# A selective scan on four engines: a quarter of the products with C on GpSimd, the sums of the softplus on TensorE

## The edit

In states 2, 5, 9 and 13 of each unit, GpSimd does the product with C (`cmul`), from a row of C loaded from DRAM, and no row is spread on TensorE. The three sums of the softplus (exp(-|x|) less its rounded part, ln, relu) become four products with the identity that TensorE adds up in the bank of `dt` (`sp_sum`); ScalarE copies the sum to `delta`. The rows of B and C are loaded one at a time into one ring of six. The scan that comes right after another one, with no product with C in between, is split in its two halves, each of which waits for its own factors only.

```
+    POOLED = (2, 5, 9, 13)
-    NB, ND, NH, AHEAD = 3, 4, 4, 3
-    Bs = ph.sb("Bs", [128, NB, 2, CS])
+    NR, ND, NH, AHEAD = 6, 4, 4, 3
+    rows = ph.sb("rows", [128, NR, CS])
...
             ph.put("sp_ln", u, h)
+            ph.put("sp_max", u, h)
             yield
+            yield from room()
+            ph.put("sp_sum", u, h)
             yield
-            ph.put("sp_max", u, h)
-            give(("dt", (u, h)), ("sp_max", k + 1))
             ph.put("du", u, h)
+            give(("dt", (u, h)), ("delta", k + 1))
...
+    def weigh(g):
+        if pooled(g):
+            ph.put("cmul", g)
+        else:
+            put_at("hc", g)
...
         ph.put("carry", g)
-        put_at("c_spread", g - 1)
+        spread_c(g - 1)                # nothing for a pooled state
         put_at("add", g - 2)
-        put_at("hc", g - 1)
+        weigh(g - 1)
         put_at("dbu", g + AHEAD)
...
 SyncE
-                    sy.dma_start(Bs[:, p % NB, :, 0:z], b_rows[u, n:n + 2, 0:z].unsqueeze(0).broadcast_to([128, 2, z])
+                    if i >= NR:
+                        before, g0 = row_users[i - NR]
+                        sy.wait_ge(S(before), upto(before, g0))
+                    sy.dma_start(rows[:, i % NR, 0:z], b_rows[u, n + (N if what == "cmul" else 0), 0:z].unsqueeze(0)
+                                 .broadcast_to([128, z])).then_inc(S(f"row_loaded{i % NR}"), 16)
...
 TensorE
+                elif kind == "sp_sum":
+                    p = taken("dt", key)[:, 0:z]
+                    pe.wait_ge(S("sp_ln"), k + 1)
+                    pe.wait_ge(S("sp_max"), k + 1)
+                    mm(p, ident, sp[:, 0, 0:z], True, False)
+                    mm(p, ident, sp[:, 1, 0:z], False, False).then_inc(S("sp_added"), 1)
+                    mm(p, ident, delta[:, u % 2, h, 0:z], False, False)
+                    mm(p, ident, du[:, u % 2, h, 0:z], False, True).then_inc(S(kind), 1)
...
                 elif kind == "add":
+                    if pooled(g):
+                        pe.wait_ge(S("cmul"), upto("cmul", g))
+                    else:
+                        pe.wait_ge(S("hc"), upto("hc", g))
...
 VectorE, scan
+                    if pooled(g - 2):
+                        first = g % 2
+                        v.wait_ge(S("exp"), 2 * g + 1)
+                        v.tensor_tensor_scan(part(H[:, g % NH, :], g, first), ...)
+                        v.wait_ge(S("exp"), 2 * g + 2)
+                        v.tensor_tensor_scan(part(H[:, g % NH, :], g, 1 - first), ...)
...
 ScalarE
+                elif kind == "du":
+                    s.wait_ge(S("sp_sum"), k + 1)
+                    s.activation(delta[:, u % 2, h, 0:z], taken("dt", key)[:, 0:z], ACT.Copy).then_inc(S("delta"), 1)
...
 GpSimd
-                    g.tensor_tensor(sp[:, 1, 0:z], sp[:, 0, 0:z], sp[:, 1, 0:z], ALU.subtract).then_inc(S("sp_rest"), 1)
...
-                    g.tensor_tensor(dl, dl, sp[:, 1, 0:z], ALU.add).then_inc(S("sp_added"), 1)
-                    g.tensor_tensor(dl, dl, rest, ALU.add).then_inc(S("delta"), 1)
...
+                elif kind == "cmul":
+                    g.wait_ge(S("scan"), i + 1)
+                    g.wait_ge(S("carry"), i + 1)
+                    g.wait_ge(S(f"row_loaded{q % NR}"), 16 * (q // NR + 1))
+                    g.tensor_tensor(inner(H[:, i % NH, :], i), inner(H[:, i % NH, :], i),
+                                    rows[:, q % NR, 0:z].unsqueeze(1).broadcast_to([128, 2, z]), ALU.mult).then_inc(S(kind), 1)
```

More of the change, by code:

```diff
@@ L156, in layer0 @@
     sp = ph.sb("sp", [128, 2, CS])
-    less1 = ph.sb("less1", [128, 1])
     sqf = sq[:, :, :].rearrange("p j c -> p (j c)")
@@ L161, in layer0 @@
     t1, szi = (zt[:, j, :].rearrange("p (j c) -> p j c", j=2) for j in range(2))
-    b_rows = nc.dram_tensor("a_brows", (80, N, CS), F32, kind="Internal").ap()
+    b_rows = nc.dram_tensor("a_brows", (80, 2 * N, CS), F32, kind="Internal").ap()
     pA = ph.ps("pA", [128, 3, 512])
@@ L200, in span, with factors, part @@
         return t[:, ::-1] if units[g // N][2] else t
-    def factors(g):
+    def factors(g, turned=True):
         at = 512 * (g % 2 + 1) - size(g) - 1
-        return span(pAf[:, at:at + 2 * size(g) + 2], g)
+        t = pAf[:, at:at + 2 * size(g) + 2]
+        return span(t, g) if turned else t
+    def part(t, g, h):
+        t = t[:, h * (size(g) + 1):(h + 1) * (size(g) + 1)]
+        return t[:, ::-1] if units[g // N][2] else t
     def inner(t, g):
@@ L410, in put_at, with pooled, last_spread, spread_c @@
             ph.put(kind, g)
+    def pooled(g):
+        return 0 <= g < G and g % N in POOLED
+    def last_spread(g):
+        while pooled(g):
+            g -= 1
+        return g
+    def weigh(g):
[3 more added lines that the diff above has]
+            put_at("hc", g)
+    def spread_c(g):
+        if not pooled(g):
+            put_at("c_spread", g)
+    def users(g):
+        return ([("cmul", g - 1)] if pooled(g - 1) else []) + ([("dbu", g + AHEAD)] if g + AHEAD < G else [])
+    row_users = [("dbu", g) for g in range(AHEAD)] + [user for g in range(G + 1) for user in users(g)]
+    loaded = [0]
+    def load_rows(done):
+        while loaded[0] < min(done + NR, len(row_users)):
+            kind, g = row_users[loaded[0]]
+            while ("b_store", (g // N,)) not in ph.rank:
+                crowded[0] = False
+                next(nxt)
+                further()
+            ph.put("row_load", loaded[0])
+            loaded[0] += 1
     def ready_for(u):
@@ L420, in layer0 @@
     banks[:] = [(signals, k) for signals, k in banks if k < 2]
-    for p in range(NB):
-        ph.put("b_load", p)
+    todo, nxt, used = [rest_of_front()], iter(()), 0
+    load_rows(0)
     ph.put("exp", 0)
@@ L425, in layer0 @@
         ph.put("dbu", g)
[L426 to L429, removed]
+        used += 1
+        load_rows(used)
     for g in range(G):
@@ L449, in layer0 @@
             ph.put("inject", u, n // 10)
[L450 to L457, removed]
+        used += len(users(g))
+        load_rows(used)
         crowded[0] = n in (8, 10)
@@ L465, in layer0 @@
             further()
-    ph.put("c_spread", G - 1)
+    spread_c(G - 1)
     ph.put("add", G - 2)
-    ph.put("hc", G - 1)
+    weigh(G - 1)
     ph.put("add", G - 1)
@@ L525, in _ @@
                     sy.wait_ge(S("dts"), u + 1)
[L526 to L529, removed]
-                    sy.wait_ge(S("b_stored"), 16 * (u + 1))
-                    if p >= NB:
-                        sy.wait_ge(S("dbu"), 2 * (p - NB) + 2)
-                    z = size(2 * p)
-                    sy.dma_start(Bs[:, p % NB, :, 0:z], b_rows[u, n:n + 2, 0:z].unsqueeze(0).broadcast_to([128, 2, z])
-                                 ).then_inc(S(f"b_loaded{p % NB}"), 16)
+                    sy.dma_start(b_rows[u, :, 0:z], fb[0:2 * N, 0:z]).then_inc(S("b_stored"), 16)
+                elif kind == "row_load":
+                    i = key[0]
+                    what, g = row_users[i]
+                    u, n = divmod(g, N)
+                    z = size(g)
+                    sy.wait_ge(S("b_stored"), 16 * (u + 1))
+                    if i >= NR:
[3 more added lines that the diff above has]
+                                 .broadcast_to([128, z])).then_inc(S(f"row_loaded{i % NR}"), 16)
         @block.tensor
@@ L643, in _ @@
                     mm(p[:, 0:z], w_dt[96:105, o + 2 * d, h * 128:(h + 1) * 128], fb[96:105, 0:z]).then_inc(S(kind), 1)
+                elif kind == "sp_sum":
+                    u, h = key
+                    z, k = CHUNK[units[u][3]][1], 2 * u + h
+                    p = taken("dt", key)[:, 0:z]
[5 more added lines that the diff above has]
+                    mm(p, ident, du[:, u % 2, h, 0:z], False, True).then_inc(S(kind), 1)
                 elif kind == "c_spread":
@@ L649, in _ @@
                     if g:
-                        pe.wait_ge(S("hc"), g)
+                        pe.wait_ge(S("hc"), upto("hc", last_spread(g - 1)))
                     else:
@@ L662, in _ @@
                         wait_lent(pe, 7)
-                    pe.wait_ge(S("hc"), g + 1)
+                    if pooled(g):
+                        pe.wait_ge(S("cmul"), upto("cmul", g))
+                    else:
+                        pe.wait_ge(S("hc"), upto("hc", g))
                     for h in range(2):
@@ L689, in _ @@
             v.memset(fb[96:105, :], 1.0).then_inc(S("padded"), 1)
-            v.memset(less1[:, :], -1.0).then_inc(S("padded"), 1)
             v.wait_ge(S("load"), 112)
@@ L711, in _ @@
             v.wait_ge(S("made"), 5 + 2 * 13 + 2)
-            v.wait_ge(S("padded"), 3)
+            v.wait_ge(S("padded"), 2)
             v.sem_inc(S("prepared"), 1)
@@ L746, in _ @@
                     v.wait_ge(S("joined"), g + 1)
-                    v.wait_ge(S("exp"), 2 * g + 2)
                     if g >= NH:
                         v.wait_ge(S("add"), g - NH + 1)
```

(45 more changed lines are left out.)

## The computation

```
delta = softplus(einsum(dts, dt_w) + dt_b)          # dts, B and C are projected from x
A = -exp(A_logs)
def step(h, (u, d, Bt, Ct)):
    h = h * exp(d[..., None] * A) + (d * u)[..., None] * Bt
    y = einsum('bkdn,bkn->bkd', h, Ct)              # sum over the 16 states n
y = y + Ds * u                                      # then summed over the four directions
```

## Baseline

| | |
|---|---|
| median of 3 runs | 10739.69 us (10725.65 to 10773.25) |
| profiled execution | 10733.76 us, span 10731.9 us |
| busy over the whole span | PE 84%, DVE 70%, ACT 56%, POOL 54% |
| VectorE in 3500 to 4000 us | 492.82 us busy |
| all scans (VectorE) | 1280 instructions, 2653.8 us |
| all products with B (GpSimd) | 1280 instructions, 2715.9 us |
| all products with C (VectorE) | 1280 instructions, 1394.9 us |

### One profiled run, no edit

The page is one execution under the profiler, slowest core; times in us unless marked ns, Lnnn a source line. Parts: engine busy times, 40 slices in busy tenths (PEclk is TensorE's granted clock), DMA queues, the critical chain, the costliest instruction groups (busy, mean ns, idle before and its releaser), DMA issues. The chain is left out here.

```text
span 10731.9 us, 163898 instructions
## 1 busy us (share of the span) xinstructions
PE 9032.5 (84%) x58878; PEld 4703.2 (44%) x58878; DVE 7541.3 (70%) x8522; ACT 6061.4 (56%) x12480; POOL 5841.6 (54%) x3881
## 2 busy tenths in 40 slices
PE   7888888988888777577688989989898998799997
PEld 3333333333333333466555555555555554433333
DVE  5999999999999998566566665555666564344442
ACT  4666667666676665111166666666666666333333
POOL 5888889888988887566433323322232331024441
PEclk9999999999999999788898999999999999899998
DMA  2222222222222222666500000000000000300004
GB/s 73 76 78 75 80 79 80 76 82 77 80 78 79 77 79 74 188 198 198 162 1 1 5 2 5 5 1 5 1 5 1 5 1 10 138 1 1 1 1 145
DMA packets 259098, 623.58 MB, mean 58 GB/s; under 512 B 26279, under 2 KB 114447, under 8 KB 255992
## 3 DMA queue, kind: packets, MB, share of 16 engines
q1 hardware_dynamic: 203672, 438.27, 12.7%
q0 software_dynamic: 51840, 169.91, 5.4%
q10 hardware_dynamic: 2784, 4.92, 0.1%
HBM read 572.09 MB, written 40.90 MB: 57 GB/s over the span
## 5 line engine op out<-in xcount | busy, mean ns | idle before, releaser
L978 POOL TENSOR_TENSOR a_dBu<-a_du,a_Bs 128x960 f32<-128x960 f32 (+1 forms) x1280 | 2715.9, 2146 | 221.2 <-DVE a_H L750 201.0
L750 DVE TENSOR_TENSOR_SCAN a_H<-a_pA,a_dBu 128x962 f32<-128x962 f32 (+1 forms) x1280 | 2653.8, 2073 | 107.2 <-ACT a_pA L919 55.7
L919 ACT ACTIVATE a_pA<-a_delta,a_al 128x480 f32<-128x480 f32 (+1 forms) x2560 | 1624.9, 639 | 1147.8 <-DVE a_H L750 1143.0
L541 PE MATMUL a_pY<-a_H,cst 128*128 128x480 f32 (+1 forms) x5120 | 2209.2, 553 | 34.5 <-ACT a_Y L936 34.5
L758 DVE TENSOR_TENSOR a_H<-a_H,a_pC 128x960 f32<-128x960 f32 (+1 forms) x1280 | 1394.9, 1090 | 80.3 <-PE a_pC L541 79.1
L541 PEld LDWEIGHTS a_pY<-a_H,cst 128*128 128x128 f32 x5120 | 973.4, 192 | 702.5 <-issue 536.6
L3433 POOL TENSOR_TENSOR e_P<-e_P 128x1024 f32<-128x1024 f32 (+1 forms) x240 | 454.7, 1920 | 954.7 <-ACT e_P L3404 950.2
L541 PE MATMUL a_pC<-a_stk,a_sel 96*128 96x480 bf16 (+1 forms) x1280 | 470.2, 367 | 515.4 <-DVE a_H L758 506.9
L1089 POOL DMA_INDIRECT b_gath<-b_tab,b_idx x648 | 614.2, 948 | 381.7 <-issue 175.6
L2459 POOL TENSOR_TENSOR c_KF<-c_KF,c_dg 128x1056 f32<-128x1056 f32 x192 | 386.3, 2013 | 677.3 <-DVE c_MX L2219 675.9
L3305 DVE TENSOR_REDUCE e_part<-e_slot 128x2 f32<-128x1024 f32 (+3 forms) x400 | 418.5, 1068 | 428.3 <-PE e_slot L3154 426.5
(11 more groups left out here) (481 smaller groups left out, 17664.3 us busy)
## 6 DMA issues: line engine op xcount, KB each, us to landing
a_Bs<-a_brows SPq DMA_DIRECT2D x512, 480.0 KB
a_Bs<-a_brows SPq DMA_DIRECT2D x128, 384.0 KB
d_W<-in_d_w SPq DMA_DIRECT2D x32, 1024.0 KB, 8.1
f_W<-in_f_w SPq DMA_DIRECT2D x32, 1024.0 KB, 7.8
b_tab<-b_TT SPq DMA_DIRECT2D x32, 576.0 KB
b_gath<-b_tab,b_idx POOLq DMA_INDIRECT x648
a_zt<-a_sz SPq DMA_DIRECT2D x36, 256.0 KB
a_sz<-a_zt SPq DMA_DIRECT2D x16, 480.0 KB
```

The costliest lines, as they stand in the source:

```text
L541: return pe.matmul(out, lhsT, rhs, start=start, stop=stop, skip_group_check=True)
L750: v.tensor_tensor_scan(span(H[:, g % NH, :], g), factors(g), span(dBu[:, g % ND, :], g), 0.0, ALU.mult, ALU.add).then_inc(S(kind), 1)
L919: s.activation(pA[:, k, at:at + z], delta[:, u % 2, h, 0:z], ACT.Exp, scale=al[:, o + 2 * d, h, n:n + 1]).then_inc(S(kind), 1)
L978: g.tensor_tensor(inner(dBu[:, i % ND, :], i), du[:, u % 2, :, 0:z], Bs[:, p % NB, i % 2, 0:z].unsqueeze(1).broadcast_to([128, 2, z]), ALU ...
```

## On the chip

Change in run time: +2.2%.

The changed kernel takes 10978.75 us (10957.77 to 11016.08, 8 runs), against 10743.91 us for the kernel before on the same chips: a ratio of 1.0215, 95% interval 1.0199 to 1.0232, about 235 us more. The forecast was 10560 us, so it missed on the other side. The last scan ends at 4254 us before and at 4504 us after (from the two traces): the time is lost in the scan stage.

What follows compares the result with a forecast made beforehand. The fullest of VectorE (about 0.88 of the old stage time), GpSimd (0.91 to 0.92) and TensorE (0.89 to 0.96) was to bound the scan stage, gaining 4 to 7% of 4200 us; taking 180 us gave 10560 us, range 10450 to 10690.

Steps and rivals of the forecast that it cites:

- The gain is what the fullest of three nearly equal engines leaves: Scan stage: the fullest of VectorE, GpSimd and TensorE limits the gain to 4 to 7% of 4200 us; 180 us taken.
- 0.96 of the old time: Scan stage: upper end of the 0.89 to 0.96 of the old time that TensorE was to need.
- VectorE's new share: Scan stage: VectorE was to need about 0.88 of the old time after losing 320 products with C.
- TensorE gets 550 us more: Scan stage: four float32 products per half unit add about 550 us on TensorE, 430 us net of C rows no longer spread.
- VectorE's saving of 320 us, partly given back: Scan stage: VectorE saves 349 us of products with C, less 30 us for split scans; some goes in waits between engines.
- A wait per product on GpSimd: Scan stage, rival: GpSimd's late products cost VectorE 1.5 us each, 480 us, giving about 10900 us; slower overall had chance 0.07.
- ScalarE's 160 extra copies do not matter: Scan stage: ScalarE's 160 added copies were held not to matter, as it is busy 338.3 us of 500.
- GpSimd's product with C costs no more than its product with B: Scan stage: GpSimd's product with C priced like its product with B, 2227 ns, 687 us in all with the narrow ones.

## Looking back

### Why the prediction was wrong

The forecast was 10560 us (10450 to 10690), 180 us faster; the kernel became 235 us slower, 10979 us.

**The main cause: four float32 products of 480 columns with the identity, put in one piece into TensorE's queue between two rows of C, twice per unit.** With the sums of the softplus on TensorE alone (no product with C moved), the kernel took 11009.2 us against 10756.0 before, ratio 1.0238. With only one of each four products left in the changed kernel it took 10700.7 us, 278 us less than with all four. With 640 idle products spread evenly over the states of the old kernel it took 10855.0 us (1.0088), with the same 640 in fours at the places of the sums 10935.8 us (1.0187). So of 2.4 points about 0.9 are the amount of work, 1.0 its standing in pieces, 0.5 the rest, each to within some 0.3 or 0.4. Part of the 1.0 goes by the clock: the lower level held for 89 us of 3500 with the fours, 7 us with the even spread.

**How it works.** Before, a state took 3.1 us at best: 2.07 us of scan and 1.04 us of product with C, back to back on VectorE. TensorE has 1.77 us of addition and 0.38 us for the row of C in that time, so about 0.95 us to spare in a state without other work. The bank of C is single: the next row can be spread only after one product with C and must be there one scan later, a slack of some 1.7 us (2.07 less the 0.38 of the spreading). A sum takes 3.3 us (3614.74 to 3618.03 us in the trace of the changed kernel), which is over three states' spare time, and the slack covers only part. VectorE's wait for the row of C rose from 47.5 to 343.6 us between 500 and 4000 us; with the sums alone on TensorE it was 203.7 us, with the idle products in fours 202.6. The Trainium skill, "TensorE: Matmul & The Clock Gate", section "Step-by-step: what each phase is for", says that matrix products stay in program order and only loads of weights are pulled ahead. By that rule a row of C cannot overtake a sum; the trace agrees, with the row ready to start at 3616.08 us and started at 3618.03.

**"The gain is what the fullest of three nearly equal engines leaves": the step that failed.** The shares of busy time were added up over the stage, and 0.96 of the old time was read as a floor that could nearly be reached. The old kernel's first stretch (500 to 1000 us) spoke against a gain there: its fullest engine, VectorE, was busy only 0.95. TensorE never came to 0.96: the fullest stretch of the changed kernel had 0.93. (VectorE's new share, given as 0.88, is 0.91 in the later stretch.) TensorE did end fullest (440 to 467 us busy of 500), but an average says nothing about one long job in an in-order queue that has to deliver a small result every 3.1 us. The proof is that the evenly loaded kernel had TensorE busy 468 and 453 us in two stretches where the changed one had 463 and 440, and was 124 us faster. The Trainium skill, "Perfetto Trace Analysis", section "Identifying the Most-Contended Engine", says that the busy share of matrix products is not a good measure of how close TensorE is to its roofline, because pipelined products look smaller in a trace. The two runs agree that the share misleads, for another reason: the place of the work in the queue.

**"TensorE gets 550 us more": right in size, and too light in weight.** The sums' products were busy 587 us. The amount alone, spread out, costs about 90 us, since TensorE, 84% busy before (2949.8 of 3500 us), already had too little slack in the states with other work.

**"VectorE's saving of 320 us, partly given back": nearly all given back.** With the sums on TensorE in both, moving four products of sixteen to GpSimd changed the time only from a ratio of 1.0238 to 1.0215, within the intervals, some 25 us. Of the miss of about 420 us, some 250 are thus the sums, and most of the rest is the saving that the forecast had kept 180 us of. Every moved product shortened one period by about 1 us, and later states waited for their row of C instead. Two reasons show in the trace and weren't separated: TensorE's work per state stays nearly the same while VectorE's time for it shrinks, and TensorE waited 170.7 us (500 to 4000 us) for GpSimd's product. Putting that addition one state later in the queue took 11429.1 us, because the scans then waited 382.5 us for their buffer. The moved products with the sums left on GpSimd were not run, so what they cost by themselves stays open.

**"A wait per product on GpSimd" as the strongest way to the other side: half of the story.** It had GpSimd's late product hold up TensorE's addition and the next row of C behind it, at 1.5 us for each product. Something of the kind did happen: TensorE waited 170.7 us for these products, and VectorE's wait for the row of C is 343.6 us with them and 203.7 us with the sums alone. But together with the shorter states it ate no more than the saving; the loss on top comes from the sums, which the forecast did not name there. The price of a long piece on TensorE wasn't worked out, though its terms (0.45 us a record, eight records, some 3.1 us a state) could be had from the old kernel's trace.

**"ScalarE's 160 extra copies do not matter": too simple.** Their busy time is small (564 ns a copy), but a copy waits in ScalarE's queue for the end of TensorE's sum, 173.4 us in all from 500 to 4000 us, and what stands behind it is late: the factors of state 14, for which VectorE waited 0.29 us per unit, and GpSimd's next work, since GpSimd waited 339.2 us for the copies. Its product with C in state 13 began 5.0 us after the scan on average, against 1.8 us in state 9. With the last two products of each sum moved behind the next row of C the kernel took 11007.2 us, no better: the wait for the row of C fell by 51 us, and the wait for factors written right behind a delayed copy rose from 20 to 86 us (from the records, 500 to 4000 us). How much the copies cost in the changed kernel stays open; the half point between the sums alone and the idle products in fours holds them and the rest of the sums' chain. VectorE's whole wait for factors, split scans included, rose from 45.5 to 165.5 us with the change, and only those 20 us of it stand right behind a copy.

**Right:** GpSimd's product with C costs no more than its product with B (2009 against 2228 ns), and the single-row loads cost nothing (10753.6 us with them alone, ratio 0.9998; in the changed kernel the rows of C landed 6.3 us or more ahead of their use).

### What to carry to other kernels

An engine that feeds the pacing engine with something small every few microseconds must be judged by the longest piece in its queue against the slack of that delivery, not by its busy share. Before moving work to such an engine, divide the piece by its spare time per step: a piece of 3.3 us with 0.95 us to spare per state delays several states. Then follow who waits for the end of the piece, queue by queue: half of the sum put behind the row of C brought the row earlier and ScalarE's factors later by about as much. Put idle work of the same size in the intended places first; it tells amount, placement and chain apart cheaply.

### What the runs showed of the hardware that was not expected

TensorE's clock fell more often in the scan stage, where it had been nearly full. The granted clock was 1.00 in both 500 us stretches looked at in the old kernel (500 to 1000 and 3500 to 4000 us) and 0.98 and 0.96 in those of the changed one; in the old kernel with 640 idle products spread evenly it stayed at 1.00. Around 3625 us, in the changed kernel:

```profile
3622.32 0.37 PE L576 MATMUL a_pC<-a_stk,a_sel 96*128 96x480 bf16 x1
3624.55 3.42 PE L576 MATMUL a_pY<-a_H,cst 128*128 128x480 f32 x4 [1.86 <-POOL a_H L1036]
...
3631.30 0.97 PE L576 MATMUL a_pY<-a_H,cst 128*128 128x480 f32 x2
```

```profile
3624.00:3631.00 7.00, 5.32 (x12) 2.86 (x13) 4.44 (x4) 2.87 (x8) 7.00 (x5) 0.76 0.48 117
```

TensorE had idled 1.86 us for GpSimd's product with C; then four records of an addition took 3.42 us instead of 1.77. The granted clock of these 7 us is 0.76: about half of them at 1.2 GHz, the rest at 2.4. In all the lower level held for 184 us between 500 and 4000 us in the changed kernel, 79 us with the sums alone, 89 us with the idle products in fours, 7 us with them spread evenly and 24 us before (from the traces' clock records); at half speed the 184 us are, by estimate, some 92 us of TensorE's work lost. It fell 43 times in the changed kernel, and in 28 of them TensorE's longest idle time just before was a wait for GpSimd's product with C. Those waits thus seem to cost TensorE twice, on an engine with little to spare. The clock alone does not make the loss: with one product left of each sum it was low for 123 us, and that kernel was faster than the one before (10700.7 us).
